# One more 1 KB load at the head of ScalarE's DMA queue in an eight-core transformer block

**Profiler page.** One profiled execution on the slowest core, in us unless ns is written; L12 is line 12 of the kernel. 1 busy time (PEld: TensorE's weight loads), 2 busy tenths in 40 slices (PEclk: granted clock), 3 DMA queues, 4 the chain that ended last, 5 costly groups with the idle time before them and its releaser, 6 DMA issues.

```text
span 268.2 us, 5138 instructions; the slowest of 8 cores (263.1 to 268.2 us)
## 1 busy us (share of the span) xinstructions
PE 258.0 (96%) x1881; PEld 209.3 (78%) x1881; DVE 213.4 (80%) x536; ACT 149.0 (56%) x304; POOL 86.4 (32%) x137
## 2 busy tenths in 40 slices
PE   8886999999999999999999999999999999999995
PEld 6886999999696878778796969696969687646444
DVE  4334489979899969987996999599969998992684
ACT  1044456786672557475667564856377447773340
POOL 3025200005154152506650705152334420293240
PEclk9997999999999999999999999999999999999999
DMA  5999999999999999999999999999999998942001
GB/s 100 280 299 338 327 315 343 328 332 341 333 324 320 317 266 306 268 327 335 270 344 276 371 253 332 301 347 310 314 332 311 327 278 211 163 121 74 2 1 39
DMA packets 22506, 72.27 MB, mean 269 GB/s; under 512 B 11205, under 2 KB 11633, under 8 KB 15697
## 3 DMA queue, kind: packets, MB, share of 16 engines
q1 hardware_dynamic: 22185, 71.73, 88.8%
q0 software_dynamic: 144, 0.20, 0.2%
q10 hardware_dynamic: 152, 0.02, 0.0%
HBM read 69.33 MB, written 0.37 MB: 260 GB/s over the span
## 4 chain that ended last, share of the span: by engine, by line
PE 85%; DMA 5%; SPq 3%; DVE 3%; issue 1%; POOL 1%; ACT 1%; DVEq 0%; POOLq 0%
PE psH L1048 25%; PE psG L1048 23%; PE psO L1128 19%; PE psY L1100 6%; DMA wq<-in_w 5%; PE psT L1091 3%; PE psH L1128 3%; PE psS L1077 3%; SPq L323 1%; POOL gs L516 1%; PE psY L1214 1%; PE psS L1214 1%; SPq L320 1%; PE psH L1273 1%; DVE us L955 1%
## 5 line engine op out<-in xcount | busy, mean ns | idle before, releaser
L1048 PEld LDWEIGHTS psH<-hT,wq 128*128 128x128 f32 x576 | 68.5, 196 | 4.6 <-DMA wq<-in_w 2.6
L1048 PE MATMUL psH<-hT,wq 128*128 128x128 f32 x576 | 68.9, 279 | 2.4 <-DMA wq<-in_w 2.4
L1048 PE MATMUL psG<-hT,wq 128*128 128x128 f32 x576 | 67.4, 275 | 0.8 <-DMA wq<-in_w 0.8
L1048 PEld LDWEIGHTS psG<-hT,wq 128*128 128x128 f32 x576 | 65.9, 192 | 1.3 <-DMA wq<-in_w 1.0
L766 DVE SCALAR_TENSOR_TENSOR cv<-psH,cw,cv 128x127 f32<-128x127 f32 (+2 forms) x216 | 56.6, 335 | 5.2 <-ACT cv L529 5.2
L529 ACT ACTIVATE cv<-psH,cb,cw 128x128 f32<-128x128 f32 x72 | 27.1, 457 | 46.2 <-PE psH L1048 46.2
L1128 PE MATMUL psO<-wo,xn 128*128 128x512 f32 x112 | 51.7, 604 | 0.0
L400 POOL TENSOR_TENSOR sq<-sq 128x256 f32<-128x256 f32 x15 | 11.1, 742 | 112.2 <-ACT sq L565 112.2
L1128 PEld LDWEIGHTS psO<-wo,xn 128*128 128x128 f32 x112 | 20.1, 189 | 22.3 <-issue 22.3
L781 DVE TENSOR_TENSOR_SCAN LM<-psS,keep_gt 128x512 f32<-128x512 f32 x32 | 37.2, 1202 | 0.0
L559 ACT ACTIVATE xn<-xg,ncol 128x128 f32<-128x128 f32 x64 | 20.4, 389 | 17.3 <-DVE xg L806 17.3
(11 more groups left out here) (234 smaller groups left out, 280.3 us busy)
## 6 DMA issues: line engine op xcount, KB each, us to landing
wq<-in_w SPq DMA_DIRECT2D x36, 1024.0 KB, 19.8
wo<-out_w SPq DMA_DIRECT2D x16, 1024.0 KB, 21.2
raw<-w_gate_up SPq DMA_DIRECT2D x11, 512.0 KB, 19.8
raw<-w_down SPq DMA_DIRECT2D x4, 704.0 KB, 18.5
gu_s<-ws_dram SPq DMA_DIRECT2D x1, 1408.0 KB, 8.3
cwt<-cond_wt SPq DMA_DIRECT2D x4, 256.0 KB, 8.9
c2wt<-cond_wt SPq DMA_DIRECT2D x1, 1024.0 KB, 8.3
lat<-lora_at SPq DMA_DIRECT2D x1, 320.0 KB, 21.9
```

The lines of the kernel that those rows point to most:

```text
L1048: last = M(ps[:, t * P:(t + 1) * P], wq[i % W_SLOTS][:, k, t * P:(t + 1) * P], hT[:, k, :], start=k == 0, stop=k == KT - 1)
```

**Old kernel.**

- median of 3 launches: 267.11 us (266.89 to 267.66)
- profiled execution, its own time: 269.96 us
- its span on the slowest core (7): 268.2 us
- spans of the other cores: 263.1 to 265.7 us
- TensorE matmul busy: 258.0 us, 96%
- VectorE busy: 213.4 us, 80%
- ScalarE busy: 149.0 us, 56%
- GpSimd busy: 86.4 us, 32%
- data moved by DMA: 72.27 MB, mean 269 GB/s
- chain that ended last: TensorE 85%, DMA 5%, SyncE's queue 3%

**Task.**

```python
def cond(x, language_ids, W, Wr, A, B):            # the first thing that runs
    base = einsum('btd,od->bto', x, W)             # W: the "dense weight", 512 x 512 float32
    logits = einsum('btd,ed->bte', x, Wr)          # router, 8 experts; plus a bias by language
    gates = softmax over the two largest logits
    h = einsum('btd,erd->bter', x, A)
    return base + 2 * einsum('bter,bte,eor->bto', h, gates, B)

x = x + mamba2(cond(x, language_ids, W, Wr, A, B), in_proj_w, ...)   # in_proj_w: the large "in_w"
x = x + ffn(cond2(x, labeler_index, ...), ...)
```

**Modification.** A tile `touched` of 16 partitions by 16 float32 is added. ScalarE issues, ahead of its five loads, a DMA that reads from `cond_wt` the first 16 rows, 64 bytes of each, into that tile (1 KB in all). Nobody reads the tile. SyncE waits for that DMA's semaphore at the very end of its program.

```diff
+        touched = sb("touched", [16, 16], F32)
...
+        weights_touched = sem("weights_touched")
...
             sy.wait_ge(stored, 32)
+            sy.wait_ge(weights_touched, 16)
...
             row_of = lambda a: a.rearrange("(a n) -> a n", a=1)
+            act.dma_start(touched[:], cond_wt[0:16, 0, 0:16]).then_inc(weights_touched, 16)
             act.dma_start(crt[:], cond_rt).then_inc(crt_loaded, 16)
             act.dma_start(idi[:], row_of(lang_id)).then_inc(lang_loaded, 16)
             act.dma_start(lab_i[:], row_of(label_id)).then_inc(label_loaded, 16)
             act.dma_start(hrow[0:1, :], row_of(dt_bias)).then_inc(head_loaded, 16)
             act.dma_start(hrow[1:2, :], row_of(a_log)).then_inc(head_loaded, 16)
```

**Outcome.** Change in run time: +1.2%.

The changed kernel is slower: 270.78 to 271.97 us against a median of 267.11 us (266.58 to 267.66), ratio 1.0124 with a 95% interval of 1.0077 to 1.0172, so about 3.3 us. The medians of the launches themselves, 271.29 and 267.11 us, lie 4.2 us apart, inside that interval.

What follows compares the result with a forecast made beforehand. In the first 24 us TensorE was taken as bound by landing weights, afterwards busy nearly throughout. The sum was 267.1 - 0.2 (half the possible stream gain) + 0 (cost on the path) = 266.9 us, range 265.9 to 268.0 us.

Steps and rivals of the forecast that it cites:

- The router weight's issue moves back by 0.44 us: On ScalarE's queue the added load takes the router weight's issue place at 0.79 us, moving it back about 0.44 us.
- Its copy then starts near 3.8 us, the router matmuls move by 0.2 us at most: Router weight's copy moves from 3.37 to near 3.8 us, ending near 4.0; router matmuls at 4.21 us move at most 0.2.
- the cost on the path: Term for delay from the later router weight reaching the kernel's end: 0 us, as a later wait swallows it.
- The 1.0 us wait for the dense weight swallows the delay: TensorE's 1.0 us wait behind the router matmuls was to absorb their delay of at most 0.2 us.
- Behind the head a delay passes on to the end one for one: After the first 24 us TensorE is busy nearly throughout, so a head start or delay reaches the end about one for one.
- The added bytes and the wait at the end cost nothing: 1 KB is nothing against 72 MB; SyncE's final wait is for a load done long before, under 0.1 us.
- The stream of weights may gain up to 0.47 us: If first access to the dense weight is slow, its setup begins 0.47 us sooner; half of that gain was taken.
- The strongest other side: Small load holds the router weight in the same queue 2 us or more; about 268.2 us, chance 0.18 for slower by over 0.3%.

**Why the prediction was wrong.**

The main cause of the measured 1.2% (about 3.3 us) is the lateness of the router weight. The added load pushed its issue from 0.79 to 1.25 us, level with that of the first 256 KB slice of the dense weight, and its packets then went between those of the slice: it landed 4.9 to 7.9 us after its issue in place of 2.6 to 3.5 us, TensorE stood idle ahead of the router matmuls (4.5 us on core 7, 4.9 us on core 3), and the whole head, which is all that TensorE does ahead of the first in_w tile, moved with it. With the added load kept first and the load of the language id moved to SyncE's queue, so that the dense weight was issued about 0.4 us later, the ratio to the kernel before was 1.0011 (0.9972 to 1.0051); with no added load, but the router weight exchanged with the load behind it and so issued at 1.32 to 1.35 us, it was 1.0136 (1.0077 to 1.0194). The language id, a 4-byte load that the router also needs, hangs on the same thing: with the added load placed between the router weight and the id, the router weight was on time, the id was late, and the ratio was 1.0063 (1.002 to 1.0106).

Point by point:

- *The router weight's issue moves back by 0.44 us.* Right: 0.46 us.
- *Its copy then starts near 3.8 us, the router matmuls move by 0.2 us at most.* This is the step that failed, and with it the term of the sum: the cost on the path was put at 0 and measured 3.3 us. The step took the 2.6 us from issue to landing as a property of the load, but it depends on what else is under way. The copy started at 6.16 to 9.22 us, and the router matmuls moved by 5.1 us on core 3. The rows for a better estimate were in the trace of before. On core 7, KB and us from issue to landing:

```profile
cwt<-cond_wt SPq DMA_DIRECT2D x4, 256.0 KB, 8.9
xT<-x_t SPq DMA_DIRECT2D x1, 256.0 KB, 2.7
...
crt<-cond_rt ACTq DMA_DIRECT2D x1, 16.0 KB, 2.6
```

  The router weight landed with the activations `x_t`, which SyncE issued within 0.01 us of it. The next large load, the first slice, was issued at 1.26 us, the very time to which the router weight was moved, and the slices took 8.9 us (the quickest of the four 4.3 to 7.9 us, by core). An estimate with the router weight landing with that quickest slice would have put the copy at 5.6 to 9.2 us, near the 6.16 to 9.22 us measured.
- *The 1.0 us wait for the dense weight swallows the delay.* Right in kind, wrong in size: on core 3 a delay of 5.1 us was met by 2.2 us of waits for weights ahead of the first in_w tile. And the delay grew on its way: the 14 warming matmuls took 3.17 us in place of 1.70 us behind the idle time, and the decay rows (inputs of the scan, computed from the same head and sent through HBM) came up to 1.54 us too late for TensorE where they had been on time.
- *Behind the head a delay passes on to the end one for one.* Right: from the first in_w tile behind the decay rows to the end of the span it was 222.7 us before and 222.6 us after, on cores 0 and 3 alike.
- *The added bytes and the wait at the end cost nothing.* Right as far as can be measured: with the added load last of its queue the ratio was 1.0003 (0.9972 to 1.0034).
- *The stream of weights may gain up to 0.47 us, if a first access to the dense weight is slow.* It did not: its slices landed 8.3 us after issue before and after, as a mean over the cores, and 7.9 us where the added load read other data.
- *The strongest other side: the small load is itself slow and holds the router weight behind it.* The place was right, the reason and the size were not. The small load landed after 2.4 to 3.4 us; what held the router weight was SyncE's queue, not the load ahead of it, as the two traces of the same issue time show (copy at 3.89 us with the first slice issued 0.4 us later, 8.84 us with it issued at once, both on core 0). The forecast gave that side 268.2 us and a chance of 0.18; by the ratio it was 2.2 us more.

The Trainium skill, page "DMA: Bandwidth & Descriptors", sections "Queues, rings and completion order" and "Issuing engines are not separate DMA queues", states that loads issued by SyncE and ScalarE run on the same 16 DMA engines, each of which goes round-robin between the queues that have work. The trace agrees as far as the sharing goes: on core 3 ScalarE's queue had 141 packets through by 3 us before and 31 after, and the next 151 took until 9 us beside 659 of SyncE's. No run shows the turns that the queues take. Why one of ScalarE's packets waits as long as it does there is not settled. DMA moved 29 to 89 GB/s between 4 and 6 us on the eight cores, before and after, against 309 to 444 GB/s between 10 and 12 us; the experiments changed which load stands in that slow stretch, and none removed it (45 to 115 GB/s).

The share of the 3.3 us that belongs to the warming matmuls was read from the trace (1.47 us where all of them run at the lower pace, 0.82 us on core 7) and not tried by itself. Core by core the losses in the two profiled executions differ: 6.1 and 5.3 us on cores 0 and 3, 2.5 to 3.5 us on five others, and -0.8 us on core 7, which waited 2.4 us for an in_w tile in the execution of before; over the eight cores the mean is 3.2 us.

**What to carry to other kernels.**

A small load on the way to the first real work is not kept clear of large ones by a queue of its own. Here it landed with the large load that was issued beside it: after 2.6 to 3.5 us beside the activations, after 4.9 to 7.9 us beside the first slice of the dense weight. A lead of 0.4 us over that slice, in place of 0.01 us, brought its copy forward by 1.0 to 5.2 us, by core. Before putting an issue ahead of others, list every load behind it, down to the 4-byte ones, with the time at which the next large load goes out elsewhere, and cost the ones that change sides with the landing time of the large load. And where the waits of the weight stream swallow part of a delay, a second chain, here the decay rows, may have less slack.

**What the runs showed of the hardware.**

- A load of 4 bytes can be as late as one of 256 KB: with the added load placed behind the router weight, the language id, issued at 1.72 us, was read at 7.80 us on core 3, where the quickest slice, issued from 1.26 us on, took 7.3 us.
- The cores split into groups. With the change the router weight landed after 4.9 to 5.1 us on cores 1, 2, 4 and 6 and after 7.3 to 7.9 us on 0, 3, 5 and 7; the kernel before has two groups as well (its quickest slice landed after 4.3 to 4.5 us on cores 1, 3, 5 and 7 and after 7.0 to 7.9 us on the others). The groups were others in the other runs, and what decides them stays open.
- A 2.4 us wait can be followed by slow matmuls. In the trace of before core 7 waited that long for its second in_w tile, and its granted clock was 0.74 from 24 to 30 us, where core 0's was 1.00; the tile took 5.46 us against 3.84 us there, and the core's span was 268.2 us against 263.1 to 265.7 us of the others. With the change and the dense weight issued later the same came on core 3: 2.56 us of wait, 5.45 us for the tile, a span of 268.5 us. The stretch on core 7 before:

```profile
24.00:30.00 6.00, 6.00 (x42) 6.00 (x42) 2.08 (x9) 1.22 (x5) 0.79 (x1) 0.74 1.00 356
```

- The granted clock in the rows isn't the whole story of TensorE's pace: on core 0, after, the 14 warming matmuls took 3.17 us at a granted 1.00, as long as on core 3 at 0.50. The 14 at the very start, from 1.25 us on, took 3.17 us on every core at a granted 1.00 too, before and after.
